# Full rows in a gated low-rank product, and another order of loads at the change of phases

## What was changed

- `ffn_lora`: the last product of a chunk takes all 128 rows of `bl_l` and `mT` instead of the first 64, and so also adds lo·lo.
- The loads of group 0's slots go from SP's list to GpSimd's, behind condition load 0 and ahead of load 1, with a semaphore of their own (`s_slots`). They wait for the stores of groups 28 and 29 and for the two counts from `order`. ACT's increment of `s_last` goes from the end of phase A to its start, so that the counts are reached by stores alone.
- PE counts `s_c2` up by 3 behind the last pair's q and k products (and a wait for the last projections), and by 1 where it counted 4.
- In the last step of phase A SP doesn't load W's units 0 and 1 in `unit_turn`; it loads both behind the last of its stores.
- ACT and DVE split W's units one place later in each of the first two pairs: the first behind the second set, the second behind the third set and the next pair's x.

```diff
@@ x_ready
-            if phase_b:
-                wait(eng, s_x[u], i, 64, 16 * IA + 64 * (n + 1))
+            if phase_b and isinstance(i, int) and i == 0 and q < 2:
+                eng.wait_ge(s_slots, 64)
+            elif phase_b:
+                wait(eng, s_x[u], i, 64, 16 * IA + 64 * (n + u))
@@ SP: body
-                    unit_turn(*here)
+                    late_units = last and u == 1
+                    unit_turn(*here, load=not late_units)
...
-                    unit_turn(here[0], here[1] + 1)
+                    unit_turn(here[0], here[1] + 1, load=not late_units)
+                    if late_units:
+                        for q in range(2):
+                            load_unit(IA, q)
@@ SP: change of phases
             sp.wait_ge(s_st[1], 16 * (IA - 1))
-            sp.wait_ge(s_st[0], begin_even)
-            sp.sem_inc(s_turn_sp, 1)
-            sp.wait_ge(s_last, begin_last)
-            sp.sem_inc(s_turn_sp, 1)
-            load_slots(0, 0, firsts[0])
             sp.wait_ge(s_st[0], 16 * IA)
             sp.wait_ge(s_last, 33)
-            load_slots(0, 1, firsts[1])
+            load_slots(0, 1, seconds)
@@ GpSimd
+            def first_slots():
+                rs = [pool.value_load(order[0:1, SRC + b:SRC + b + 1], min_val=0, max_val=NB - 1) for b in range(4)]
...
+                pool.wait_ge(s_st[0], 16 * (IA - 1))
+                pool.wait_ge(s_st[1], 16 * (IA - 1))
+                pool.wait_ge(s_st[0], begin_even)
+                pool.sem_inc(s_turn_pool, 1)
+                pool.wait_ge(s_last, begin_last)
+                pool.sem_inc(s_turn_pool, 1)
+                for b, r in enumerate(rs):
+                    pool.dma_start(group_cols(0, b * BT, BT),
+                                   x1[bass.ds(r, 1), :, :].rearrange("a p n -> (a p) n")).then_inc(s_slots, 16)
-            for n in range(NLOAD):
+            load_condition(0)
+            first_slots()
+            for n in range(1, NLOAD):
                 load_condition(n)
@@ ACT: b_step (DVE's in the same way)
-                    unit_hi(IA, 2 * q, range(NPC), 2 * q)
                 y_set(i, q, 1)
                 if first and q < 2:
-                    unit_hi(IA, 2 * q + 1, range(NPC), 2 * q + 1)
+                    unit_hi(IA, 2 * q, range(NPC), 2 * q)
                 if not (last and q == 3):
                     x_hi(i, q + 1, phase_b=True)
                 y_set(i, q, 2)
+                if first and q < 2:
+                    unit_hi(IA, 2 * q + 1, range(NPC), 2 * q + 1)
                 y_set(i, q, 3)
@@ PE: a_step, behind the q and k products
+                if not more:
+                    pe.wait_ge(s_z, NP)
+                    pe.sem_inc(s_c2, TS - 1)
@@ PE: ffn_lora
-                mm(dst, bl_l[0:R, c], mT[0:R, :], start=False, stop=True).then_inc(s_f, 1)
+                mm(dst, bl_l[:, c], mT[:, :], start=False, stop=True).then_inc(s_f, 1)
@@ PE: start of phase B
-            pe.sem_inc(s_c2, TS)
+            pe.sem_inc(s_c2, 1)
```

More of the change, by code:

```diff
@@ L219, in build @@
         s_order = sem("order_ready")
-        s_x = [sem("x_even_loaded"), sem("x_odd_loaded")]
+        s_x, s_slots = [sem("x_even_loaded"), sem("x_odd_loaded")], sem("first_slots_loaded")
         s_st = [sem("x1_even_stored"), sem("x1_odd_stored")]
@@ L351, in store_unit, with unit_turn @@
                 sp.dma_start(dst, split_w[:, q % 2, :, :]).then_inc(s_us[q % 2], 16)
-            def unit_turn(i, q):
+            def unit_turn(i, q, load=True):
                 wait(sp, s_wul, i, 4 * NPC, NPC * (q - 1))
@@ L360, in unit_turn @@
                     store_unit(i, q - 2)
-                load_unit(i, q)
+                if load:
+                    load_unit(i, q)
             def batches(i, u):
@@ L421, in _ @@
             sp.wait_ge(s_order, 1)
-            firsts = [batches(0, u) for u in range(2)]
-            begin_even, begin_last = [sp.value_load(order[0:1, BEGIN + n:BEGIN + n + 1], min_val=1,
-                                                    max_val=16 * IA + 33) for n in range(2)]
+            seconds = batches(0, 1)
             sp.wait_ge(s_st[0], 16 * (IA - 1))
@@ L459, in body_b @@
                         sp.sem_inc(s_turn_sp, 1)
-                        wait(sp, s_x[u], i, 64, 16 * IA + 64)
+                        wait(sp, s_x[u], i, 64, 16 * IA + 64 * u)
                         sp.sem_inc(s_turn_sp, 1)
@@ L525, in load_condition @@
                                    ).then_inc(s_pt[t], 16)
+            def first_slots():
+                rs = [pool.value_load(order[0:1, SRC + b:SRC + b + 1], min_val=0, max_val=NB - 1) for b in range(4)]
+                begin_even, begin_last = [pool.value_load(order[0:1, BEGIN + n:BEGIN + n + 1], min_val=1,
+                                                          max_val=16 * IA + 33) for n in range(2)]
+                pool.wait_ge(s_st[0], 16 * (IA - 1))
[7 more added lines that the diff above has]
+                                   x1[bass.ds(r, 1), :, :].rearrange("a p n -> (a p) n")).then_inc(s_slots, 16)
             pool.wait_ge(s_wl, NCH)
             pool.wait_ge(s_order, 1)
-            for n in range(NLOAD):
+            load_condition(0)
+            first_slots()
+            for n in range(1, NLOAD):
                 load_condition(n)
@@ L637, in a_body @@
                     a_step(i, q, last)
+            act.sem_inc(s_last, 1)
             act.wait_ge(s_bias, 16)
@@ L658, in store_half @@
                 act.dma_start(x1[NB - 4:NB, :, n].rearrange("b p n -> p b n"), last_g[:, :, n]).then_inc(s_last, 16)
-            act.sem_inc(s_last, 1)
             out_chunks(IA - 1, 1, range(6))
@@ L1044, in b_step @@
                     gating(pi, pu, 1)
+                y_set(i, q, 1)
                 if first and q < 2:
                     unit_lo(IA, 2 * q, range(NPC), 2 * q)
-                y_set(i, q, 1)
-                if first and q < 2:
-                    unit_lo(IA, 2 * q + 1, range(NPC), 2 * q + 1)
                 if j == 0 and before:
@@ L1055, in b_step @@
                 y_set(i, q, 2)
+                if first and q < 2:
+                    unit_lo(IA, 2 * q + 1, range(NPC), 2 * q + 1)
                 y_set(i, q, 3)
```

## The computation

```python
x = x + attn(cond(x, wc, itok))
#   cond: einsum('bct,bcd->bdt', x, wc[itok])          64 x 64 mix of the rows of a batch
#   attn: qkv = . @ Wqkv + bqkv (d = 256); softmax(q k^T / 16) v @ Wo + bo, one head
x = x + ffn(cond2(x, w2, itok))
#   cond2: y = x @ w2[itok]^T, 1024 x 1024 for each condition
#   ffn(y): y @ W^T + b + sel, with four ranks 8, 16, 32, 64 of one low-rank pair:
#     scores = y @ gate_w^T + gate_b; p = softmax(scores); r = argmax
#     sel = (y @ A[:r]^T @ B[:, :r]^T) * (p_r / p_r)
```

## Where the time went without the edit

| | us |
|---|---|
| median of three runs | 2372.76 (2371.93 to 2373.62) |
| profiled execution | 2369.65 |
| its span, first to last instruction | 2368.0 |
| PE busy (share of the span) | 2306.8 (97%) |
| DVE busy | 1242.3 (52%) |
| ACT busy | 956.5 (40%) |
| POOL busy | 38.5 (2%) |
| mean granted clock of TensorE | 0.993 |

### Profiler output for the unedited kernel

How to read it: one execution, slowest core, us unless ns; L and a number is a source line. 1 busy time by engine, 2 the same in 40 slices (tenths; PEclk the granted TensorE clock), 3 DMA queues, 4 the chain that set the end, 5 groups by cost and what they waited for, 6 DMA issues and landing times.

```text
span 2368.0 us, 73775 instructions
## 1 busy us (share of the span) xinstructions
PE 2306.8 (97%) x28506; PEld 1730.6 (73%) x28506; DVE 1242.3 (52%) x3466; ACT 956.5 (40%) x2459; POOL 38.5 (2%) x84
## 2 busy tenths in 40 slices
PE   7899999999999689999999999999999999999998
PEld 4677777777777478787878787878787878787775
DVE  7677777777777554343334343433344334433443
ACT  5577777777777432222222222222222222222221
POOL 0000000000000000000000000000000000000000
PEclk9999999999999999999999999999999999999999
DMA  7766767677777732141213141214215132231302
GB/s 271 289 244 253 279 249 282 248 288 255 273 269 261 272 115 109 38 144 37 81 64 140 41 147 70 71 40 141 75 65 187 37 108 79 102 108 37 126 20 107
DMA packets 108927, 356.45 MB, mean 151 GB/s; under 512 B 27568, under 2 KB 28720, under 8 KB 79152
## 3 DMA queue, kind: packets, MB, share of 16 engines
q1 hardware_dynamic: 97872, 280.89, 32.8%
q0 software_dynamic: 9792, 71.31, 8.0%
q10 hardware_dynamic: 1056, 1.05, 0.1%
HBM read 218.99 MB, written 134.22 MB: 149 GB/s over the span
## 4 chain that ended last, share of the span: by engine, by line
PE 93%; DMA 3%; DVE 2%; SPq 1%; issue 1%; ACT 1%; DVEq 0%
PE bank L1258 20%; PE bank L1229 19%; PE bank L1127 19%; PE bank L1231 10%; PE bank L1260 9%; PE bank L1084 3%; PE bank L1086 3%; PE bank L1085 3%; PE bank L1268 2%; DMA stage<-w_in 2%; PE bank L1240 1%; PE bank L1267 1%; DVE wf L834 1%; DMA xr<-x 1%; PE bank L1242 1%
## 5 line engine op out<-in xcount | busy, mean ns | idle before, releaser
L1229 PE MATMUL bank<-xs,w 128*128 128x128 f16 x8192 | 627.7, 220 | 23.0 <-DVE xs L841 23.0
L1127 PE MATMUL bank<-w,xs 128*128 128x384 f16 x3072 | 557.8, 329 | 5.0 <-DVE w L854 5.0
L1229 PEld LDWEIGHTS bank<-xs,w 128*128 128x128 f16 x8192 | 474.7, 98 | 30.8 <-issue 23.5
L1258 PE MATMUL bank<-y,wf 128*128 128x512 f16 x2048 | 485.9, 380 | 0.6 <-DVE xr L886 0.6
L672 ACT ACTIVATE zh<-bank 128x256 f32<-128x256 f32 x256 | 98.2, 384 | 825.9 <-PE bank L1231 823.0
L1127 PEld LDWEIGHTS bank<-w,xs 128*128 128x128 f16 x3072 | 291.8, 99 | 167.4 <-issue 5.9
L1231 PE MATMUL bank<-xs,w 128*128 128x64 f16 x8192 | 406.6, 193 | 0.0
L882 DVE SCALAR_TENSOR_TENSOR xr<-bank,xr 128x256 f32 (+1 forms) x256 | 108.7, 425 | 478.8 <-PE bank L1268 416.7
L1231 PEld LDWEIGHTS bank<-xs,w 128*128 128x128 f16 x8192 | 336.6, 98 | 0.0
L1258 PEld LDWEIGHTS bank<-y,wf 128*128 128x128 f16 x2048 | 181.2, 98 | 205.0 <-DVE xr L886 0.8
L1260 PE MATMUL bank<-y,wf 128*128 128x256 f16 x2048 | 265.4, 273 | 0.0
(11 more groups left out here) (156 smaller groups left out, 2070.0 us busy)
## 6 DMA issues: line engine op xcount, KB each, us to landing
stage<-w_in SPq DMA_DIRECT2D x68, 1024.0 KB, 8.9
w<-ws POOLq DMA_DIRECT2D x68, 1024.0 KB, 6.1
ws<-wf SPq DMA_DIRECT2D x64, 1024.0 KB, 6.6
xr<-x SPq DMA_DIRECT2D x128, 256.0 KB, 3.5
out<-xr SPq DMA_DIRECT2D x128, 256.0 KB, 2.4
xr<-x_in SPq DMA_DIRECT2D x31, 1024.0 KB, 8.0
x<-xr SPq DMA_DIRECT2D x31, 1024.0 KB, 4.4
wcf<-wc_in SPq DMA_DIRECT2D x128, 32.0 KB, 4.5
```

Of the source, the lines that this page charges most:

```text
L1127: e = mm(zps[q % 2][h][:, 0:384], lhs, rhs[:, k, h * 384:(h + 1) * 384], start=(k == 0 and lhs is a and rhs is wq_h), stop=(k == K - 1 and ...
L1229: mm(both, hi[:, k, c], x_k, start=(k == 0), stop=False)
L1258: mm(fps[m % 2][:, :], wf_h[:, k, c], yhl[:, u, k, :], start=(k == 0), stop=False)
```

## Timing with the edit

The edit saved 2.5% of the run time.

The changed kernel takes 2311.84 us (median of 4 runs, 2311.46 to 2312.76), the kernel before, beside it, 2372.35 (2370.32 to 2373.62): ratio 0.9746, 95% interval 0.9731 to 0.9761. The profiled execution took 2312.16 us, its span is 2310.5.

What follows compares the result with a forecast made beforehand. PE bounds phase B, and a slot load's wait holds it between the phases; 51.7 + 9.3 = 61.0 us off the profiled 2369.65 gives 2308.65, and with 3.1 to the median 2311.8; range 2299 to 2323.

Steps and rivals of the forecast that it cites:

- Part 1: Phase B's low-rank term: full 128 rows remove two gaps per chunk, 0.202 us in each of 256, saving 51.7 us.
- rivals A to C: Phase B: one gap remains, 2337.6, 0.06; full product costs like 64-row, 2363.5, 0.05; granted clock falls, 2461, 0.02.
- Part 2: Change from phase A to B: earlier loads and restart bring FFN's first product to 864.5, gaining 9.3 us.
- phase A's end later than 816.5: Sign of being wrong, at the change of phases: phase A ends after 816.5 us.
- Rival D': Change of phases: units in time, last store by 821, clock up; up to 20.6 + 51.7, 2300.5; chance 0.10.
- (a): End of phase A: GpSimd issues four slot loads by 793, landed by 800; 17.32 us leave the chain.
- (b): End of phase A: 1 MB of slots beside the last unit's load delays it 1.5 us, between nothing and 3.0.
- D: Delay of phase A's end, taken as 1.5 us, which moves everything after it.
- (c): Between phases: three weight quarters move through 800 to 807; the fourth, issued near 815.7 + D, is in time.
- (d): Phase B's start: PE restarts at 817.6 + D instead of 833.08; a clock fall costs 0 to 2.3 us.
- The last store: Change of phases: ACT's last store lands at 825 + D, not 833.8, scaled by the MB moved.
- Unit 2 and the rest: Early phase B: W's unit 2 issued 836.1, landing 843.9; next pair 848.9; PE waits 2.2 at unit 3's split; FFN 864.5.

Runs made afterwards that it cites:

- the early restart: Changed kernel with units 2, 3 loaded before slots and splits spread, plus first pair's x split before phase A's last residuals, PE not awaiting those; 2302.15 us.
- the run with units behind slots: Changed kernel with the loads of W's units 0 and 1 moved behind group 1's slots in SP's list; 2309.54 us, one run.
- part 1 alone: Kernel before with only full rows in the last product of a chunk; 2319.66 us, ratio 0.9787.
- the run with the 64-row product first: Changed kernel with the low-rank products exchanged: bl_l on 64 rows first, full-row bl_h last; 2364.36 us, one run.

## Looking back

### Why the prediction was right

**Part 1 (51.7 us) held step by step.** 52.5 in the profiles, 51.0 alone. Both gaps belonged to the 64-row product, the full one costs what the line above it costs, and PE stayed the bound at clock 1.00 (rivals A to C fall). The rule of the Trainium skill, "TensorE: Matmul & The Clock Gate", section "Why this matters for your kernels", that few rows take as long as 128 (named in the prediction), is borne out only beside products of the same rows: 0.12 us from 64 to 64 rows, 0.11 from 128 to 128. Where the two alternate, as here, the trace goes against it.

**Part 2 (9.3 us) held in direction and in most steps; 7.4 to 7.5 measured.** That the sum came within 0.5 us of the medians is in part luck: in the profiles part 2 gave 1.8 less than forecast and part 1 0.8 more. One of the prediction's signs of being wrong came up, phase A's end later than 816.5: its last product starts at 817.27. But 2.5 us of that lie ahead of the change. Less these, FFN's first product came at 866.3, where 864.5 was forecast. Rival D' asked for the last store by 821 and a clock that stays up; the store landed at 830.46, and the clock fell. By its steps, times from group 29's store:

- (a) Slots on GpSimd: its issues, at 793.21 and later, are 5.3 us behind the store, forecast 5 to 8. They landed 8.9 to 10.8 us after issue, later than "by 800", without harm.
- (b) D = 1.5: phase A's last product starts 28.3 us after the store in the two profiles without early loads, 29.35 in the changed kernel, and 28.8 to 30.7 in all ten with early slots: D is 0.5 to 2.4. The size was right, the mechanism was not. The premise that the last unit had its queue to itself was misread: in the 10 us of its load SP's queue moved 3.8 MB before the change too. What the profiles show instead: the unit lands later, so that PE resumes 0.2 to 1.0 us later; PE comes to that wait 0.7 us sooner (12.5 us behind the store, 13.2 before, for a cause that stays open), so the wait grew from 1.85 to between 2.7 and 3.5 us; and behind it the clock fell, which it had not done before and which costs 0.3 to 1.5 us up to the last product. In the changed kernel that is 0.8 + 0.3. Windows of it:

```profile
801.00:803.00 2.00, 0.00 (x0) 0.00 (x0) 2.00 (x4) 2.00 (x7) 0.34 (x1) 1.00 1.00 416
803.00:805.00 2.00, 1.30 (x10) 1.12 (x11) 1.59 (x7) 0.61 (x2) 0.00 (x0) 0.55 1.05 438
```

- (c) Quarters: GpSimd's timeline, changed kernel. The fourth landed 9.4 us after its issue, at 828.45, and PE's fourth set, 10.9 us after the restart, started at 832.14 without idle: in time, as forecast, with 3.7 us to spare, 2.7 of them because PE first ran at half clock (without it the set would have come 8.2 us behind the restart). (In the early restart, with the clock up, it was 1.15 us late.)

```profile
793.21 2.37 POOL L539 DMA_DIRECT2D xr<-x  x4 [700.70 <-DMA x<-xr]
799.18 0.54 POOL L523 DMA_DIRECT2D w<-ws  x1 [3.61 <-PEq L1184]
...
819.05 0.53 POOL L523 DMA_DIRECT2D w<-ws  x1 [17.71 <-PEq L1321]
```

- (d) Restart: forecast 32.2 + D behind the store, measured 33.3 at a D of 1.1. PE's idle was 3.71 us, forecast 4 to 6. The clock fell there too.
- The last store: the mis-sized term. Forecast 10.5 us after its issue (825 against 814.53), measured 12.35, 1.9 more; the scaling by MB took a 1 KB line for as good as an 8 KB one (the queues under the run with units behind slots). By the profiles this is the whole miss of part 2, as the other terms cancel: FFN's first product was forecast 79.1 us behind the store and came at 80.85.
- Unit 2 and the rest: 11.5 us from the store's landing to its issue (forecast 11.1), landing 7.4 (7.8), 4.97 from its split to the third pair (4.96), and 14.4 from there to FFN (14.1). The gate of that pair came 5.24 us behind the pair's start (5.0), but the wait in it was 0.75 and not 2.2: the pair's first set ran at half clock, which I had not counted there, and that time fell into the gate's wait. The gate of the first pair, 2.36 idle, has the same cause and I had not seen it. It cost nothing in the chain of waits, which goes through unit 2's load: ACT began that split at 849.40, when the load landed.

### What to carry to other kernels

In a stream of full-row products (here fp16, 256 columns, clock 1.00) one product over 64 rows costs 0.2 us more than its columns, at its two sides; if the other rows can hold anything harmless, or wanted, give it all 128. When a wait is taken out at the head of a chain, list what the next consumers wait for and in which queue it is issued: counted from group 29's store PE restarted 14.3 us earlier, and 6.8 of these were handed back before FFN's first product. A load that stood behind twelve others in one queue was the largest taker: moving eight of the twelve behind it won 3.8 back. And place work that waits for a late transfer behind the work that doesn't.

### What was not expected of the hardware

- PE's clock and the idle time before it, in the fourteen profiles of this study from 790 to 885 us: behind idle times of 1.0 to 1.85 us the granted clock stayed at 1.00, behind 2.62 us and more it went to 0.50 every time, and between 2.06 and 2.37 us it did either. It fell behind 2.06 us (part 1 alone) and stayed up behind 2.22 (before); behind 2.36 us at the first gate it fell in the changed kernel and not in the run with the 64-row product first. So the length of the idle time alone does not decide it in that range. A wait of 2.7 to 3.5 us where it had been 1.85 cost 0.3 to 1.5 us more at half speed.
- A 512 KB store in 1 KB lines took 3.9 us without W's units 0 and 1 (2 MB of loads in 8 KB lines) beside it, 12.35 us with them, and 19.3 beside what the kernel before moved in that stretch. There, from 821 to 827 us, the three queues moved 256, 247 and 256 packets, but GpSimd's 1.84 MB, SP's 0.45 and the store's 0.25.
